# Changing which engines take two of the eight low pieces of the expert weights, and when

## The chip, the cores and the metric

The kernel runs on all 8 cores of one Trainium2 chip, each core with one image of a batch of 8, with nothing exchanged between cores. The metric is the device time of one execution in microseconds, that of the slowest core, as the median of several runs. In the profile PE is TensorE, DVE is VectorE, ACT is ScalarE, POOL is GpSimd and SP is the engine that issues the DMAs.

## The reference

One block of a metaformer on x of shape (8, 256, 32, 32): linear attention over the 1024 positions with a residual, then, token by token, a layer norm and a gated mix of 8 expert matrices with a second residual. Cut to what is computed:

```
x = x + conv_attention(layernorm_over_channels(x))      # 8 heads of 32; Q, K = elu(.) + 1
    KV  = einsum(K, V);  Z = 1 / (Q . sum(K) + eps)
    out = einsum(Q, KV, Z) -> 1x1 conv wo
t = tokens of x                                          # 1024 tokens of 256
n = layernorm(t)
gate = softmax(n @ W_gate + b_gate);  thr = 0.25 * sigmoid(n @ W_thr + b_thr)
w = max(gate - thr, 0);  w = w / sum(w)
t = t + sum_e w[e] * (n @ W_exp[e] + b_exp[e])
```

## The kernel before

Each core holds 1024 tokens as 8 tiles of 128. The order of every engine's work is written out by hand: one function per operation, and for each engine a list of calls at the end of its block. Engines hand over by counting semaphores, and an instruction that waits holds up everything behind it on its engine.

The first stage (up to about 32 us) loads x and the weights, makes the statistics, projects keys and queries, forms the product of keys and values, and mixes it with the output weights. DVE and ACT carry the elementwise work, with GpSimd beside them. The second stage is a loop of 8 steps, one for each tile of tokens. For tile t: `attend(t)` multiplies the queries by the mix, `residual(t)` on DVE adds the input and makes x2, `turn_tokens(t)` transposes x2 on TensorE, ACT rounds it to a high part (`tokens_high`), DVE makes the rest (`tokens_low`), `gate(t)` and four calls of `experts(t, n)` are the wide matmuls, and DVE computes the gate (`gate_logits`, `gate_choice`) and adds the experts up (`add`). `token_power(t)` on ACT and `scale_tokens(t)` on GpSimd give the token's scale `rstd2`, for which `gate_logits(t)` waits.

So as to multiply in three fast passes in place of one slow one, each operand is split: high = rounded value, low = value minus high. The expert weights `we_raw` (256 x 2058) are split in 8 pieces, two halves (k = 0, 1) of four groups of columns:

```
GROUPS = [slice(0, GC + 2 * C)] + [slice(GC + 2 * g * C, GC + 2 * (g + 1) * C) for g in (1, 2, 3)]
PIECES = [(0, 0), (1, 0), (0, 1), (1, 1), (0, 2), (1, 2), (0, 3), (1, 3)]
DVE_PIECES = (0, 2)
```

ACT makes the high part of piece n with `experts_high(n)` (line 484), in the order 0 to 7. The low part, `experts_low(n)`, is one subtraction of two operands that both lie in SBUF, 128x512 (piece 0 and 1: 128x522): on DVE it is line 655, on GpSimd line 350. Before the change DVE takes pieces 0 and 2, and GpSimd takes 1, 3, 4, 5, 6, 7. GpSimd runs `dot_queries(1)` (line 357) between 4 and 5; DVE's `denominator_sums(1)` (line 725) waits for it. TensorE waits for the pieces in `split_ready(g)`, called ahead of `gate(0)`, `experts(0, 0)`, `experts(0, 1)` and `experts(0, 2)` for groups 0 to 3: it counts how many of the pieces up to the last one of group g belong to DVE and how many to GpSimd.

The other lines that the prediction speaks of: DVE 699 `queries_in` (two tiles), 755 `residual`, 761 `mix_low`, 771 `tokens_low`, 780 `gate_logits`, 789 the first operation of `gate_choice`, 818 `add`; ACT 536 `token_power`, 546 the first exponential of `gate_exp`; GpSimd 371 and 373 `scale_tokens`, 394 `add_seventh`; TensorE 936 the body of all wide products, 1062 `turn_tokens`. In the names of the profile `x` is x2, `n_lo` is the low part of the tokens, and `bank` is any PSUM bank.

Of the kernel before, what the change touches and what calls it, by code (L numbers as in the profile page):

```python
# [39 lines left out]

GROUPS = [slice(0, GC + 2 * C)] + [slice(GC + 2 * g * C, GC + 2 * (g + 1) * C) for g in (1, 2, 3)]
PIECES = [(0, 0), (1, 0), (0, 1), (1, 1), (0, 2), (1, 2), (0, 3), (1, 3)]
DVE_PIECES = (0, 2)


def need(engine, semaphore, count):
    if count > 0:
        engine.wait_ge(semaphore, count)
# [6 lines left out]
def pair(p):  # L55
    return slice(2 * p, 2 * p + 2)
# [6 lines left out]
def padded(at):  # L63
    return slice(AHEAD + at.start, AHEAD + at.stop)


def build(nc, x_cm, x_tm, wk, wq, wv, wv_last, wo, b_rows, b_wide, w_gated, b_exp, out):
    ctx = ExitStack()
    with ctx:
# [9 lines left out]
        def f32(ap):  # L79
            return ap.bitcast(F32)  # L80
# [211 lines left out]
        def _(gp):  # L292
# [41 lines left out]
            def value_weights():  # L334
                gp.wait_ge(ld_wv, 16)
                gp.wait_ge(ld_wv_last, 16)
                gp.tensor_tensor(wv_t[:, 0], wv_t[:, 0], wv_rep[:, :], ALU.subtract).then_inc(wv_set, 1)
                gp.tensor_tensor(wv_t[0:P - 1, 1], wv_t[0:P - 1, 1], wv_rep[0:P - 1, :], ALU.subtract).then_inc(wv_set, 1)
# [8 lines left out]
            def experts_low(n):  # L347
                k, cols = PIECES[n][0], padded(GROUPS[PIECES[n][1]])
                gp.wait_ge(we_hi_set, n + 1)
                gp.tensor_tensor(we_lo[:, k, cols], we_raw[:, k, cols], f32(we_hi[:, k, cols]),  # L350
                                 ALU.subtract).then_inc(we_lo_gp, 1)

            def dot_queries(p):
                gp.wait_ge(k_sum_set, 1)
                gp.wait_ge(q_set, p + 1)
                need(gp, den_set, p - 1)
                gp.tensor_tensor(q_dot[:, p % 2], q_o[:, pair(p)], k_sum[:, :].unsqueeze(1).to_broadcast([P, 2, C]),
                                 ALU.mult).then_inc(q_dot_gp, 1)

            def scale_queries(p):  # L360
                gp.wait_ge(z_set, p + 1)
                need(gp, q_turned, p - 1)
                gp.tensor_tensor(heads(qz[:, p % 2]), heads(q_o[:, pair(p)]),
                                 z[:, pair(p)].rearrange("p t h -> p (t h)").unsqueeze(2).to_broadcast([P, 2 * HEADS, HD]),
                                 ALU.mult).then_inc(qz_gp, 1)

            def scale_tokens(t):
                i = t % 4
                gp.wait_ge(power_set, t + 1)
                need(gp, w_scale_set, t - 3)  # L370
                gp.tensor_scalar(var2[:, i:i + 1], power[:, i:i + 1], 1.0 / C, EPS_LN2, ALU.mult, ALU.add).then_inc(rstd2_step, 1)
                gp.wait_ge(rstd2_step, 2 * t + 1)
                gp.tensor_tensor(rstd2[:, i:i + 1], var2[:, i:i + 1], neg_half[:, 0:1], ALU.pow).then_inc(rstd2_step, 1)
# [61 lines left out]
            add_bias(1)  # L435
            value_weights()
            experts_low(1)
            experts_low(3)
            experts_low(4)
            dot_queries(1)  # L440
            experts_low(5)
            experts_low(6)
            experts_low(7)
            scale_tokens(0)
            scale_queries(1)
            scale_tokens(1)
            dot_queries(2)
# [189 lines left out]
        def _(dve):  # L637
# [14 lines left out]
            def experts_low(n):  # L652
                k, cols = PIECES[n][0], padded(GROUPS[PIECES[n][1]])
                dve.wait_ge(we_hi_set, n + 1)
                dve.tensor_tensor(we_lo[:, k, cols], we_raw[:, k, cols], f32(we_hi[:, k, cols]),  # L655
                                  ALU.subtract).then_inc(we_lo_dve, 1)
# [38 lines left out]
            def queries_in(p):  # L695
                dve.wait_ge(q_projected, 2 * p + 2)
                for i in range(2):
                    t, at = 2 * p + i, slice(i * C, (i + 1) * C)
                    dve.scalar_tensor_tensor(q_banks[p][:, at], q_banks[p][:, at], rstd1[:, t:t + 1],  # L699
                                             b_kq1[:, C:2 * C], ALU.mult, ALU.add).then_inc(q_t_set, 1)  # L700
# [7 lines left out]
            def dot_queries(p):  # L708
                dve.wait_ge(q_set, p + 1)
                dve.wait_ge(ksum_done, 1)  # L710
                dve.tensor_tensor(q_dot[:, p % 2], q_o[:, pair(p)], p_ksum.unsqueeze(1).to_broadcast([P, 2, C]),
                                  ALU.mult).then_inc(q_dot_dve, 1)
# [6 lines left out]
            def denominator_sums(p):  # L719
                if p == 0:  # L720
                    dve.wait_ge(q_dot_dve, 1)
                    dve.wait_ge(xk_set, K2)
                else:
                    dve.wait_ge(q_dot_gp, p)
                dve.tensor_reduce(summed(p), heads(q_dot[:, p % 2]), AX.X, ALU.add).then_inc(den_set, 1)  # L725
# [11 lines left out]
            def scale_queries(p):  # L737
                dve.wait_ge(z_set, p + 1)
                dve.tensor_tensor(heads(qz[:, p % 2]), heads(q_o[:, pair(p)]),  # L739
                                  inverse(p).unsqueeze(2).to_broadcast([P, 2 * HEADS, HD]), ALU.mult).then_inc(qz_dve, 1)  # L740
# [6 lines left out]
            def residual(t):  # L747
                dve.wait_ge(attended, t + 1)
                dve.wait_ge(x_res_set, t // 2 + 1)
                if t == 0:  # L750
                    dve.wait_ge(mean1_set, 1)
                need(dve, n_turned, t - 3)
                need(dve, w_stack_step, 3 * (t - 3))
                need(dve, power_set, t - 3)
                dve.scalar_tensor_tensor(x2[:, t % 4], p_o[:, 0:C], mean1[:, t:t + 1], x_res[:, t],  # L755
                                         ALU.subtract, ALU.add).then_inc(x2_set, 1)
                dve.tensor_tensor(w_row[:, t % 4, E:ROWS], mean1[:, t:t + 1], p_o[:, C:C + 1], ALU.subtract).then_inc(x2_set, 1)
# [11 lines left out]
            def tokens_low(t):  # L769
                dve.wait_ge(n2_hi_set, t + 1)  # L770
                dve.tensor_tensor(flat(n2_lo[:, t % 2]), p_tn[:, 0:C], f32(flat(n2_hi[:, t % 2])),  # L771
                                  ALU.subtract).then_inc(n2_lo_set, 1)

            def gate_logits(t):
                i = t % 2
                if t == 0:
                    dve.wait_ge(ld_og, 16)
                dve.wait_ge(gated, t + 1)
                dve.wait_ge(rstd2_step, 2 * t + 2)
                dve.scalar_tensor_tensor(logit[:, i], p_g[:, 0:E + 1], rstd2[:, t % 4:t % 4 + 1], b_g,  # L780
                                         ALU.mult, ALU.add).then_inc(gate_step, 1)
                dve.wait_ge(gate_step, GATE_OPS * t + 1)
                dve.tensor_reduce(neg_max[:, i:i + 1], logit[:, i, 0:E], AX.X, ALU.max, negate=True).then_inc(gate_step, 1)
# [129 lines left out]
            denominator_sums(0)  # L913
            invert_denominators(0)
            scale_queries(0)
            experts_low(2)
            denominator_sums(1)
            queries_in(2)
            invert_denominators(1)
# [1 line left out]
            mix_low()  # L921
            tokens_low(0)
            residual(1)
            queries_in(3)
            gate_logits(0)
            queries_map(2)
# [6 lines left out]
        def _(pe):  # L933
# [141 lines left out]
            def split_ready(g):  # L1075
                done = range(1 + max(n for n in range(len(PIECES)) if PIECES[n][1] == g))
                pe.wait_ge(we_lo_dve, len([n for n in done if n in DVE_PIECES]))
                need(pe, we_lo_gp, len([n for n in done if n not in DVE_PIECES]))

# [181 lines left out]
```

## Time and profile before

| | |
|---|---|
| median of 3 runs | 92.88 us (92.81 to 94.54) |
| the profiled execution's own time | 92.94 us |
| its span, first to last instruction, slowest core | 91.1 us |
| spans of the 8 cores | 90.3 to 91.1 us |
| outside the span (92.94 - 91.1) | 1.84 us |

The span is taken from the core that was slowest in that execution. Times in the rows are counted from the start of its span. A row of the timeline gives start, duration, engine, line, operation, output and inputs, and in brackets how long the engine sat idle ahead of it and who ended the wait. A duration contains whatever holds up an instruction once it has been issued to its engine.

### The profile page before, as it was taken

The numbers are of one execution on the slowest core, as the hardware profiler recorded it, in microseconds if no ns is written. First come the engines' busy times: TensorE is split into PE (matmuls) and PEld (weight loads), VectorE is DVE, ScalarE is ACT, GpSimd is POOL, SyncE is SP. The second block draws the span as 40 slices with busy tenths as digits, with TensorE's granted clock in tenths as the row PEclk, the third lists the DMA queues.
The fourth block names the chain that finished last, engine by engine and source line by source line (L and its number), as shares of the span: only waits on it lengthen the run. The fifth ranks groups of instructions, "written<-read, shape, count | busy, mean of one in ns | idle before, by whom it ended". The sixth has DMA issues, their size and how long they took to land.

```text
span 91.1 us, 1715 instructions; the slowest of 8 cores (90.3 to 91.1 us)
## 1 busy us (share of the span) xinstructions
PE 86.3 (95%) x472; PEld 74.9 (82%) x472; DVE 71.1 (78%) x229; ACT 44.1 (48%) x131; POOL 61.8 (68%) x126
## 2 busy tenths in 40 slices
PE   6969999999999989999999999999999999999970
PEld 6947888888898768898888889889889789888860
DVE  1107797999979998999797989795887776799790
ACT  4200746779898665650745163256084264372200
POOL 6700658899929998940679998689918638649710
PEclk9999999999999999999999999999999999999999
DMA  2799998994000000000000100101000101001011
GB/s 68 205 271 313 276 276 249 316 341 161 0 4 4 0 0 0 0 4 0 7 0 0 58 0 5 53 4 65 0 0 4 54 0 40 18 0 58 7 61 58
DMA packets 4651, 6.78 MB, mean 74 GB/s; under 512 B 705, under 2 KB 2081, under 8 KB 4642
## 3 DMA queue, kind: packets, MB, share of 16 engines
q1 hardware_dynamic: 4640, 6.67, 23.6%
q8 instruction: 4, 0.07, 0.3%
q14 instruction: 5, 0.04, 0.2%
q10 hardware_dynamic: 2, 0.00, 0.0%
HBM read 5.62 MB, written 1.05 MB: 73 GB/s over the span
## 4 chain that ended last, share of the span: by engine, by line
PE 81%; DVE 9%; DMA 5%; issue 1%; SPq 0%; DVEq 0%
PE bank L936 65%; PE bank L998 8%; DMA x_in<-in_x_cm 5%; DVE acc_last L870 2%; PE bank L1062 2%; DVE we_lo L655 2%; PE bank L1035 1%; DVE bank L725 1%; PE bank L1130 1%; PE bank L1011 1%; PE bank L964 1%; PE bank L957 1%; DVE bank L699 1%; DVE qz L739 1%; DVE y L870 1%
## 5 line engine op out<-in xcount | busy, mean ns | idle before, releaser
L936 PE MATMUL bank<-we_hi,n_hi 128*128 128x512 f32 (+2 forms) x82 | 22.5, 356 | 0.0
L936 PE MATMUL bank<-we_hi,n_lo 128*128 128x512 f32 (+2 forms) x82 | 21.8, 347 | 0.0
L936 PE MATMUL bank<-we_lo,n_hi 128*128 128x512 f32 (+2 forms) x82 | 21.6, 344 | 0.0
L936 PEld LDWEIGHTS bank<-we_lo,n_hi 128*128 128x128 f32 x82 | 14.2, 188 | 2.1
L936 PEld LDWEIGHTS bank<-we_hi,n_lo 128*128 128x128 f32 x82 | 14.1, 188 | 2.1 <-DVE n_lo L771 0.2
L818 DVE SCALAR_TENSOR_TENSOR acc<-bank,w_scale,acc 128x256 f32<-128x256 f32 x28 | 13.5, 481 | 0.8 <-PE bank L936 0.4
L936 PEld LDWEIGHTS bank<-we_hi,n_hi 128*128 128x128 f32 x82 | 13.2, 189 | 0.9
L350 POOL TENSOR_TENSOR we_lo<-we_raw,we_hi 128x512 fp32r<-128x512 f32 (+1 forms) x6 | 8.9, 1497 | 1.7 <-ACT we_hi L484 1.7
L536 ACT ACTIVATE square<-x 128x256 f32<-128x256 f32 x8 | 3.3, 418 | 12.7 <-DVE x L755 12.7
L400 POOL TENSOR_TENSOR triple<-bias_sum,x_in 128x256 f32<-128x256 f32 x7 | 5.2, 736 | 5.3 <-ACT x_in L574 5.2
L936 PE MATMUL bank<-q_w,x_in 128*128 128x256 f32 x32 | 7.7, 379 | 0.0
L541 ACT ACTIVATE n_hi<-bank 128x256 fp32r<-128x256 f32 x8 | 3.1, 384 | 9.4 <-PE bank L1062 9.3
L998 PE MATMUL bank<-k_o,n 128*128 128x256 f32 x32 | 7.2, 379 | 0.0
L998 PEld LDWEIGHTS bank<-k_o,n 128*128 128x128 f32 x32 | 6.1, 190 | 0.8
L936 PEld LDWEIGHTS bank<-q_w,x_in 128*128 128x128 f32 x32 | 5.9, 190 | 0.7
L405 POOL TENSOR_TENSOR y<-acc,triple 128x256 f32<-128x256 f32 x7 | 5.2, 736 | 1.0
L388 POOL TENSOR_TENSOR pair_sum<-x_in 128x256 f32<-128x256 f32 x7 | 5.2, 737 | 0.5 <-ACT x_in L557 0.5
L936 PEld LDWEIGHTS bank<-k_w,x_in 128*128 128x128 f32 x24 | 4.6, 190 | 1.0 <-issue 0.5
L320 POOL TENSOR_SCALAR var<-stats 128x2 f32<-128x2 f32 x4 | 0.8, 211 | 6.6 <-DVE stats L664 6.6
L936 PE MATMUL bank<-k_w,x_in 128*128 128x256 f32 x24 | 5.3, 379 | 0.0
L394 POOL TENSOR_TENSOR bias_sum<-pair_sum,x_in 128x256 f32<-128x256 f32 x7 | 5.2, 737 | 0.0
L344 POOL TENSOR_TENSOR x_res<-x_tok,b_og 128x512 f32<-128x512 f32 x4 | 5.1, 1284 | 0.0
(140 smaller groups left out, 193.8 us busy)
## 6 DMA issues: line engine op xcount, KB each, us to landing
we_raw<-in_w_gated SPq DMA_DIRECT2D x4, 512.0 KB, 9.5
x_in<-in_x_cm SPq DMA_DIRECT2D x4, 256.0 KB, 5.1
x_tok<-in_x_tm SPq DMA_DIRECT2D x4, 256.0 KB, 6.6
out_x<-y SPq DMA_DIRECT2D x8, 128.0 KB, 1.8
wkq_t<-in_wk SPq DMA_DIRECT2D x1, 256.0 KB, 2.5
wkq_t<-in_wq SPq DMA_DIRECT2D x1, 256.0 KB, 7.3
wv_t<-in_wv SPq DMA_DIRECT2D x1, 256.0 KB, 7.6
wo_raw<-in_wo SPq DMA_DIRECT2D x1, 256.0 KB, 8.9
```

Source lines behind the costliest of these rows:

```text
L344: gp.tensor_tensor(x_res[:, pair(p)], x_tok[:, pair(p)], b_o.unsqueeze(1).to_broadcast([P, 2, C]), ALU.add).then_inc(x_res_set, 1)
L350: gp.tensor_tensor(we_lo[:, k, cols], we_raw[:, k, cols], f32(we_hi[:, k, cols]), ALU.subtract).then_inc(we_lo_gp, 1)
L388: gp.tensor_tensor(pair_sum[:, :], scaled[:, t % 2, 0], scaled[:, t % 2, 1], ALU.add).then_inc(pair_set, 1)
L394: gp.tensor_tensor(bias_sum[:, :], pair_sum[:, :], scaled7[:, t % 2], ALU.add).then_inc(bias_sum_set, 1)
L400: gp.tensor_tensor(triple[:, :], bias_sum[:, :], b_term[:, t % 2], ALU.add).then_inc(triple_set, 1)
L405: gp.tensor_tensor(y[:, t], acc[:, t % 2], triple[:, :], ALU.add).then_inc(y_set, 1)
L536: act.activation(square[:, :], x2[:, i], ACT.Square, accum_out=power[:, i:i + 1]).then_inc(power_set, 1)
L541: act.activation(flat(n2_hi[:, t % 2]), p_tn[:, 0:C], ACT.Copy).then_inc(n2_hi_set, 1)
L818: dve.scalar_tensor_tensor(acc[:, i], psum, w_scale[:, i, e:e + 1], acc[:, i] if base is None else base, ALU.mult, ALU.add).then_inc(acc_s ...
L870: dve.scalar_tensor_tensor(acc_last[:, :] if to is None else to, source, w_scale[:, i, e:e + 1], acc_last[:, :] if base is None else base, ...
L936: m = pe.matmul(to, a, b, start=first and n == 0, stop=last and n == len(terms) - 1)
L998: last = pe.matmul(xk_banks[c][:, 0:C], n1[:, t, half(c)], k_o[:, t], start=t == 0, stop=t == TILES - 1)
```

## The change

Piece 2 (half 0 of group 1) goes from DVE to GpSimd, where it stands behind piece 1. Piece 6 (half 0 of group 3) goes from GpSimd to DVE, where it stands behind `residual(1)`. On GpSimd `dot_queries(1)` moves from behind piece 4 to behind piece 3, and `scale_tokens(0)` from behind piece 7 to ahead of it. Each engine has as many pieces as before. What TensorE, ACT and SP issue is unchanged, but for the numbers for which `split_ready` waits.

```diff
-DVE_PIECES = (0, 2)
+DVE_PIECES = (0, 6)
...
             value_weights()
             experts_low(1)
+            experts_low(2)
             experts_low(3)
+            dot_queries(1)
             experts_low(4)
-            dot_queries(1)
             experts_low(5)
-            experts_low(6)
+            scale_tokens(0)
             experts_low(7)
-            scale_tokens(0)
             scale_queries(1)
...
             scale_queries(0)
-            experts_low(2)
             denominator_sums(1)
             queries_in(2)
             invert_denominators(1)
...
             residual(1)
+            experts_low(6)
             queries_in(3)
             gate_logits(0)
```

On DVE, at the end of the first stage and at the gate of tile 0 (`we_lo` is the low part of the expert weights):

```order
-L655 TENSOR_TENSOR we_lo<-we_raw,we_hi 128x512
 L725 TENSOR_REDUCE bank<-q_dot 128x16
 L699 SCALAR_TENSOR_TENSOR bank<-bank,rstd,b_kq 128x256 x2
@@ -44,4 +43,5 @@
 L755 SCALAR_TENSOR_TENSOR x<-bank,mean,x_res 128x256
 L757 TENSOR_TENSOR w_row<-mean,bank 128x1
+L655 TENSOR_TENSOR we_lo<-we_raw,we_hi 128x512
 L699 SCALAR_TENSOR_TENSOR bank<-bank,rstd,b_kq 128x256 x2
 L780 SCALAR_TENSOR_TENSOR logit<-bank,rstd,b_og 128x9
```

The piece has left its place ahead of the second denominator and stands between the second residual and the last queries, ahead of the gate's logits.

On GpSimd, from the second and third piece to the scaled queries (`var`, `rstd` are `scale_tokens(0)`, `qz` is `scale_queries(1)`):

```order
 L350 TENSOR_TENSOR we_lo<-we_raw,we_hi 128x512 x2
 L357 TENSOR_TENSOR q_dot<-q_o,k_sum 128x512
-L350 TENSOR_TENSOR we_lo<-we_raw,we_hi 128x512 x3
+L350 TENSOR_TENSOR we_lo<-we_raw,we_hi 128x512 x2
 L371 TENSOR_SCALAR var<-power 128x1
 L373 TENSOR_TENSOR rstd<-var,neg_half 128x1
+L350 TENSOR_TENSOR we_lo<-we_raw,we_hi 128x512
 L363 TENSOR_TENSOR qz<-q_o,z 128x512
```

Three pieces in a row behind `q_dot` have become two, then the scale of tile 0, then one. That piece 2 has come in ahead of piece 3, and piece 4 behind `q_dot`, cannot be seen here, since these rows read alike.

## Rows read from the trace of the kernel before

**Rows 1.** The page: busy time by engine, and TensorE's granted clock in 40 slices.
```profile
PE 86.3 (95%) x472; PEld 74.9 (82%) x472; DVE 71.1 (78%) x229; ACT 44.1 (48%) x131; POOL 61.8 (68%) x126
PEclk9999999999999999999999999999999999999999
```

**Rows 2.** The chain that ended last, in order of time: start, us, what.
```profile
28.66 1.69 DVE we_lo L655
...
32.51 0.42 PE bank L1062 x2
...
44.77 3.96 PE bank L936 x24
...
59.22 3.57 PE bank L936 x24
```

**Rows 3.** Timeline of PE, 30 to 34 us.
```profile
30.11 1.12 PE L936 MATMUL bank<-mix,q_turn 128*128 128x258 f32 x4
31.07 1.02 PE L936 MATMUL bank<-q_w,x_in 128*128 128x256 f32 x4
32.49 0.44 PE L1062 MATMUL bank<-ident,x 128*128 128x128 f32 x2 [0.39 <-DVE w_row L757]
32.76 1.04 PE L936 MATMUL bank<-mix,q_turn 128*128 128x258 f32 x4
```

**Rows 4.** Timeline of DVE, 28 to 36 us.
```profile
28.58 1.77 DVE L655 TENSOR_TENSOR we_lo<-we_raw,we_hi 128x512 fp32r<-128x512 f32 x1
30.27 0.68 DVE L725 TENSOR_REDUCE bank<-q_dot 128x16 f32<-128x512 f32 x1
...
32.01 0.42 DVE L755 SCALAR_TENSOR_TENSOR x<-bank,mean,x_res 128x256 f32<-128x256 f32 x1
...
33.84 0.48 DVE L755 SCALAR_TENSOR_TENSOR x<-bank,mean,x_res 128x256 f32<-128x256 f32 x1
...
34.30 0.88 DVE L699 SCALAR_TENSOR_TENSOR bank<-bank,rstd,b_kq 128x256 f32<-128x256 f32 x2
35.48 0.23 DVE L780 SCALAR_TENSOR_TENSOR logit<-bank,rstd,b_og 128x9 f32<-128x9 f32 x1 [0.30 <-POOL rstd L373]
```

**Rows 5.** Timelines of POOL and DVE where both run pieces, 22 to 31 us.
```profile
22.70 1.76 DVE L655 TENSOR_TENSOR we_lo<-we_raw,we_hi 128x522 fp32r<-128x522 f32 x1
22.61 1.29 POOL L350 TENSOR_TENSOR we_lo<-we_raw,we_hi 128x522 fp32r<-128x522 f32 x1
23.90 1.69 POOL L350 TENSOR_TENSOR we_lo<-we_raw,we_hi 128x512 fp32r<-128x512 f32 x1
...
28.52 1.28 POOL L357 TENSOR_TENSOR q_dot<-q_o,k_sum 128x512 f32<-128x512 f32 x1
29.75 1.73 POOL L350 TENSOR_TENSOR we_lo<-we_raw,we_hi 128x512 fp32r<-128x512 f32 x1
```

**Rows 6.** Timelines of ACT, POOL and DVE, 43 to 45 us.
```profile
43.24 0.42 ACT L536 ACTIVATE square<-x 128x256 f32<-128x256 f32 x1 [3.29 <-DVE x L755]
43.56 0.19 ACT L536 ACTIVATION_READ_ACCUMULATOR square<-x 128x1 f32 x1
44.17 0.20 ACT L546 ACTIVATE thr_exp<-logit 128x1 f32<-128x1 f32 x1
43.84 0.27 POOL L371 TENSOR_SCALAR var<-power 128x1 f32<-128x1 f32 x1 [3.67 <-ACT square L536]
44.70 0.74 POOL L394 TENSOR_TENSOR bias_sum<-pair_sum,x_in 128x256 f32<-128x256 f32 x1
44.40 0.15 DVE L789 TENSOR_SCALAR thr_den<-thr_exp 128x1 f32<-128x1 f32 x1 [0.35 <-ACT thr_exp L546]
```

**Rows 7.** Timelines of DVE and PE, 46.8 to 48.3 us.
```profile
46.89 0.42 DVE L771 TENSOR_TENSOR n_lo<-bank,n_hi 128x256 fp32r<-128x256 f32 x1
47.22 1.00 DVE L818 SCALAR_TENSOR_TENSOR acc<-bank,w_scale,acc 128x256 f32<-128x256 f32 x2
47.36 0.51 PE L936 MATMUL bank<-we_hi,n_lo 128*128 128x266 f32 x2
47.76 0.50 PE L936 MATMUL bank<-we_hi,n_hi 128*128 128x256 f32 x2
```

## The prediction

> **What bounds the kernel now.** I read the page first. TensorE is busy 95% of the span, DVE 78%, GpSimd 68%, and the granted clock is at its upper level in all 40 slices [rows 1]. So time can be saved or lost only where TensorE stands, and the chain of waits says where. The reader is to see two places in it [rows 2]. First, from 28.66 the chain runs over DVE, through the piece that the change takes away (1.69 us of the chain), until TensorE can start the first transposes of tokens at 32.51. From there to the end of the eight steps every link is TensorE. But, second, the stretch of 24 matmuls from 44.77 takes 3.96 us where the same stretch of a later step, from 59.22, takes 3.57: 0.39 us of waiting hides in it, which the list of waits does not name. The timelines show whom it waits for [rows 7]: DVE's low part of the tokens ends at 46.89 + 0.42 = 47.31, and TensorE's pass with it starts at 47.36; the first of DVE's next two additions ends at 47.22 + 0.48 = 47.70 (half the pair), and the matmuls into the bank that it frees start at 47.76. So in step 1 TensorE is running behind DVE, 0.05 us after each of its results.
>
> That is the point of the case. From the gate of tile 0 on, DVE has its work in a row up to step 1, with two idle gaps only: 0.30 us ahead of the logits, for GpSimd's scale [rows 4], and 0.35 us ahead of the choice of step 1, for ACT's exponential [rows 6]. The second gap is no slack: ACT's square starts on DVE's x2, and the exponential comes in turn behind it, so a later DVE makes ACT later by as much. After step 1 nothing catches up, as TensorE has no idle time left. What the change does to the end is therefore what it does to the start of DVE's logits (35.48 now). I call that shift D.
>
> **The change part by part.**
>
> *The piece taken from DVE's first stage.* DVE's piece costs 30.27 - 28.58 = 1.69 us [rows 4]. GpSimd's `q_dot`, for which the next reduction waits, must be early enough. GpSimd's row 23.90 + 1.69 = 25.59 is now piece 2 [rows 5]; piece 3 and `q_dot` follow at 1.29 and 1.28, to 28.16, ahead of DVE's 28.58. (`q_dot` also needs the key sums from ACT; as DVE has time in hand until 31.27, below, it could come 1.3 us later without harm.) So the reduction starts at 28.58, and DVE is ready for residual(0) at 32.01 - 1.69 = 30.32. It can't use all of this: attend(0) ends at 30.11 + 1.12 = 31.23 [rows 3]. Results are taken up about 0.04 later (32.76 + 1.04 = 33.80, and DVE's second residual at 33.84), so residual(0) runs from 31.27 to 31.75, at 0.48 like the one that waited. The reason is new: TensorE in place of DVE, and 0.74 us are won, not 1.69.
>
> *What TensorE gets of it.* It idled 0.39 us ahead of the transposes, so it was free at 32.10 by the row's end. Its matmuls overlap: the row of 1.12 at 30.11 is followed at 31.07, 0.16 before its end. So the transposes start at about 31.94, 0.55 earlier than 32.49 [rows 3]. x2 at 31.75 is in time. attend(1) and its end move with them, and DVE's residual(1) starts at 33.84 - 0.55 = 33.29.
>
> *GpSimd around it.* Piece 5 is now followed by the scale of tile 0. Pieces 4 and 5 end at 28.16 + 2 x 1.29 = 30.74, so the scale waits for ACT. In step 1 ACT's square starts at 43.24 and its accumulator ends at 43.75, 0.51 later; GpSimd's scale starts 0.09 after that, and its next instruction 0.86 after the scale's start (44.70 - 43.84) [rows 6]. From 31.75 + 0.04 this gives 32.30, 32.39 and 33.25: GpSimd starts piece 7 at 33.25. Alone it takes 1.29, to 34.54. The scale itself is ready at 33.25, so the logits' gap of 0.30 us goes.
>
> *The piece put into DVE's row.* It is issued at 33.29 + 0.46 (34.30 - 33.84, [rows 4]) = 33.75, while GpSimd is in piece 7. What it costs there is the main question. The rows show that a subtraction of two SBUF operands on DVE doesn't run beside GpSimd's: the first, issued at 22.70, ends at 24.46, which is 0.56 after GpSimd's instruction ended (22.61 + 1.29 = 23.90); the second, issued at 28.58, ends at 30.35, 0.55 after `q_dot`'s 29.80. Each time GpSimd's next instruction, 1.69 and 1.73 long, has some 0.4 more than the 1.29 of the one ahead [rows 5]. So DVE waits for the whole instruction that is in its way and needs 0.56 after it, and GpSimd's next waits in turn. Here that gives 34.54 + 0.56 = 35.10. DVE's following instruction starts 0.08 before a row's end (30.35 to 30.27), so the last queries start at 35.02 in place of 34.30: +0.72. Their rows end at 34.30 + 0.88 = 35.18 now, and the logits could start at 35.10 but for the gap, so 35.48 - 35.10 = 0.38 comes back. D = 0.72 - 0.38 = +0.34 us.
>
> The Trainium skill's page "SBUF — State Buffer", section "SBUF: two separate sides", states this as an exclusive lock on a pair of ports that DVE (with two SBUF inputs) and GpSimd share, held for the full instruction by whichever starts first. The rows agree, twice. By this rule the piece has no fixed price: its price is what is left of piece 7, which is why the row of 1.77 isn't simply carried over.
>
> *Cover.* Everything else moved is hidden. GpSimd's scaled queries of pair 1 come 0.5 us late through the lock, but ahead of TensorE's use. TensorE enters step 0 half a microsecond early and meets DVE's results D late, so the 0.55 is given back in step 0 (at the low part of the queries for attend(2), then at the low tokens in step 1).
>
> *Sum.* The end moves by D: 92.94 + 0.34 = 93.28 against the profiled execution, which was 0.06 over the median of 92.88; against that 93.2. The bounds of the unknown cost, from the nearest rows: DVE's piece at the least needs the 0.56 (if nothing is in its way), then the last queries start at 33.75 + 0.56 - 0.08 = 34.23, D = -0.07 - 0.38 = -0.45. At the most it is issued as GpSimd's piece starts and costs 1.29 + 0.56: start at 35.52, D = 1.22 - 0.38 = +0.84. I take +0.34, by the computed start of piece 7, and keep both ends.
>
> **The rivals.**
>
> A. *DVE behind a full piece.* If GpSimd starts piece 7 later than 33.25, by x up to 0.50 us, DVE waits x longer and the end moves with it, up to D = +0.84: 93.7 us, slower. It decides as soon as x is over 0.2. Against it: each link of the 33.25 has a row. For it: ACT has its transposes' copy and other work around there, and 1.77 is what both of DVE's pieces cost so far; with 1.69 from issue to issue D is 0.75.
>
> B. *DVE first.* If GpSimd starts piece 7 after 33.75, DVE takes its piece at once and GpSimd waits: D = -0.45, 92.4 us. For it: 0.5 us is a small margin on a chain of ACT and GpSimd. Against it: nothing in the rows delays that chain by so much. The Trainium skill's "VectorE: DVE Perf Modes", section on the TRN2 errata, gives an fp32 subtraction of 512 columns as (512 + 151) / 0.96, 0.69 us; with that in place of 0.56 B would end 0.13 later. No row of before shows such a piece undisturbed.
>
> C. *DVE doesn't bind.* If the wait of 0.39 us in step 1 were not DVE's doing, TensorE would keep its 0.55 and might lose the 0.39 too: -0.94, 91.9 us. Against it: the two starts 0.05 after DVE's results.
>
> A and B lie close together, and GpSimd's spans are rough: a start in the record need not be the start of its reads. The Trainium skill's "Perfetto Trace Analysis", section "GPSIMD Engine Instruction", asks to go by start-to-start spacing there. The 1.29 above is such a spacing (22.61 to 23.90), so the rule leaves the sum as it is, and no row tells the start of the reads apart.
>
> **How the numbers follow.** The forecast (D from +0.15 to +0.55) has 0.55, A (beyond it) 0.20, B (down to -0.45 and what lies between) 0.18, C 0.05, and 0.02 for the rest. The likeliest is 93.2, with a range of its own from 93.0 to 93.4. The range over the cases runs from 92.4 (B) to 93.7 (A), and 0.1 is added at each end, as two of the three runs of before lie 0.07 apart; C is left out. 2% of 92.88 is 1.86 us, about what a measurement of this kernel can tell from no change; no case reaches it. So within 2% has 0.96, and 0.02 stays on each side for what no row shows: a mechanism that would need a wait more than twice as long as any above.
>
> **What would show it right or wrong.** In the profile after: TensorE's transposes at about 31.9 with no wait for DVE; the idle gap ahead of DVE's logits gone; DVE's piece from 33.75 with a duration near 1.35 (35.10 - 33.75), between 0.6 (B) and 1.85 (A); GpSimd's piece 7 from 33.25, and its scaled queries longer than those of the later pairs; the logits at 35.8; the low part of the tokens of step 1 and TensorE's pass behind it 0.34 later than 47.36. If DVE's piece is as short as 0.6, B holds; if the logits are late and the end isn't, DVE wasn't the bound, and the chain of step 1 was read wrongly. If the piece has 1.35 and the end moves by less than D, slack in step 0 or 1 was overlooked.

## The result and the profile after

In the first comparison the kernel after took 93.80 us in the median (7 runs), the kernel before 93.19 (7 runs); the ratio of the two is 1.0079, with a 95% interval from 1.0042 to 1.0116. That is within 2%, and slower. A second comparison with more runs (experiment e1_repeat, below) gave 93.45 us (12 runs) against 93.05 (29 runs), 1.0031 with an interval from 1.0012 to 1.0050. Some executions are slowed by several per cent (99.6 and 102.5 us of after, 103.61 and 103.89 of before); the medians count them, while the ratios and the mean spans below leave them out. By the ratios the change costs 0.73 us in the first comparison and 0.29 in the second.

The profiled execution of after took 93.8 us, with a span of 92.0 us, 0.9 more than before. From the page of after the busy times, and from the list of its cores the mean granted clock of the slowest:

```profile
PE 86.9 (94%) x472; PEld 75.3 (82%) x472; DVE 70.7 (77%) x229; ACT 44.2 (48%) x131; POOL 61.6 (67%) x126
core 6: 92.0 us, clock 1.000
```

Little has moved against [rows 1]: DVE has 0.4 us less in its instructions, and the clock is the same. So the 0.9 us have to be found by place. The chain of waits of after, in order of time (start, us, what):

```profile
2.09 7.33 DMA x_in<-in_x_cm
...
14.98 0.43 PE bank L964 x2
...
34.49 1.27 DVE we_lo L655
...
47.89 0.42 DVE n_lo L771
48.35 1.35 PE bank L936 x8
```

and the links before that answer to the first two:

```profile
1.15 4.53 DMA x_in<-in_x_cm
...
14.26 0.43 PE bank L964 x2
```

Two things are to be seen. First, the load of x on the core that was slowest landed at 2.09 + 7.33 = 9.42, where it had landed at 5.68 before (other links follow there, so not all of this difference reaches the end). Both chains then meet in the same product of TensorE (line 964), at 14.26 before and 14.98 after: 0.72 of the 0.9 us are there already. Nothing in front of 22 us was changed. Second, from DVE's piece on, the chain of after runs over DVE as far as 47.89, the low tokens of step 1, and only then over TensorE, where before it was put down to TensorE from 32.51 on [rows 2].

To part the two, I count from an instruction that lies ahead of every edit in DVE's row, and that waits for TensorE: DVE's mask of the key-value product (line 745, `kv`). Timeline of DVE before, the mask and the last output (the logits between them are in [rows 4]):

```profile
26.41 0.42 DVE L745 TENSOR_TENSOR kv<-bank,mask 128x256 f32<-128x256 f32 x1
88.41 0.48 DVE L870 SCALAR_TENSOR_TENSOR y<-bank,w_scale,acc_last 128x256 f32<-128x256 f32 x1
```

Timeline of DVE after, the same two, with what lies around the moved piece:

```profile
27.13 0.42 DVE L745 TENSOR_TENSOR kv<-bank,mask 128x256 f32<-128x256 f32 x1
...
31.99 0.48 DVE L755 SCALAR_TENSOR_TENSOR x<-bank,mean,x_res 128x256 f32<-128x256 f32 x1 [0.86 <-PE bank L936]
...
33.95 0.48 DVE L755 SCALAR_TENSOR_TENSOR x<-bank,mean,x_res 128x256 f32<-128x256 f32 x1
...
34.41 1.36 DVE L655 TENSOR_TENSOR we_lo<-we_raw,we_hi 128x512 fp32r<-128x512 f32 x1
35.69 0.87 DVE L699 SCALAR_TENSOR_TENSOR bank<-bank,rstd,b_kq 128x256 f32<-128x256 f32 x2
36.48 0.21 DVE L780 SCALAR_TENSOR_TENSOR logit<-bank,rstd,b_og 128x9 f32<-128x9 f32 x1
...
89.41 0.48 DVE L870 SCALAR_TENSOR_TENSOR y<-bank,w_scale,acc_last 128x256 f32<-128x256 f32 x1
```

From the mask to y are 88.41 - 26.41 = 62.00 us before and 89.41 - 27.13 = 62.28 after; over all eight cores it is 62.00 to 62.06 and 62.27 to 62.30. I call this the stretch. The change costs it 0.28 us. The other 27.13 - 26.41 = 0.72 of the profile's difference lie ahead of the mask, and ahead of 14.98 as just seen, and vary from core to core and run to run: the mask starts between 25.59 and 26.41 on the eight cores before, and between 25.66 and 27.13 after. From the mask to the logits are 9.07 us before and 9.35 after, +0.28; from the logits to y 52.93 in both. So the whole cost is there before the logits of tile 0.

Timeline of GpSimd after, around its last piece:

```profile
33.11 0.19 POOL L371 TENSOR_SCALAR var<-power 128x1 f32<-128x1 f32 x1 [1.84 <-ACT square L536]
33.39 0.56 POOL L373 TENSOR_TENSOR rstd<-var,neg_half 128x1 f32<-128x1 f32 x1
33.92 1.31 POOL L350 TENSOR_TENSOR we_lo<-we_raw,we_hi 128x512 fp32r<-128x512 f32 x1
35.18 1.50 POOL L363 TENSOR_TENSOR qz<-q_o,z 128x512 f32<-128x512 f32 x1
```

and timeline of TensorE after, the transposes and its passes with DVE's low parts in steps 0 and 1:

```profile
32.65 0.38 PE L1062 MATMUL bank<-ident,x 128*128 128x128 f32 x2
...
40.43 0.51 PE L936 MATMUL bank<-mix_hi,q_turn_lo 128*128 128x258 f32 x2 [0.46 <-DVE q_turn_lo L766]
...
48.35 0.51 PE L936 MATMUL bank<-we_hi,n_lo 128*128 128x266 f32 x2
```

The transposes no longer wait for DVE, where they waited 0.39 us [rows 3]. TensorE gives the time back at 40.43, where it waits 0.46 us for the low queries, and it starts its pass with the low tokens of step 1 at 48.35, 0.46 after DVE issued them at 47.89, as before (47.36 - 46.89 = 0.47, [rows 7]).

### The profile page after: what moved, and what is told of

Same layout as the page of the kernel before. It is cut to its first block, busy times and chain, and to the rows that moved or that the text cites. A ratio compares the mean times of both kernels' runs of the same rounds, so it can differ in the third digit from the quotient of the medians.

```text
span 92.0 us, 1715 instructions; the slowest of 8 cores (90.6 to 92.0 us)
## 1 busy us (share of the span) xinstructions
PE 86.9 (94%) x472; PEld 75.3 (82%) x472; DVE 70.7 (77%) x229; ACT 44.2 (48%) x131; POOL 61.6 (67%) x126
## 4 chain that ended last, share of the span: by engine, by line
PE 69%; DVE 14%; DMA 8%; issue 3%; SPq 1%; ACT 1%; DVEq 0%
PE bank L936 54%; DMA x_in<-in_x_cm 8%; PE bank L998 8%; DVE acc_last L870 2%; DVE acc L818 2%; PE bank L1062 1%; PE bank L1035 1%; DVE we_lo L655 1%; PE bank L1130 1%; PE bank L1011 1%; PE bank L1020 1%; DVE bank L699 1%; DVE q_o L704 1%; DVE q_turn_lo L766 1%; DVE den L725 1%
## 5 line engine op out<-in xcount | busy, mean ns | idle before, releaser
L350 POOL TENSOR_TENSOR we_lo<-we_raw,we_hi 128x512 fp32r<-128x512 f32 (+1 forms) x6 | 8.1, 1363 | 0.0
L371 POOL TENSOR_SCALAR var<-power 128x1 f32<-128x1 f32 x8 | 1.6, 201 | 6.2 <-ACT square L536 5.7
```

## The experiments

The theory (T1 in the expectations): the end moves by as much as DVE's logits of tile 0, DVE's piece pays for what is left of GpSimd's piece 7, and what the first comparison shows above 0.28 us comes from the start of the execution. The rivals: the change costs the program itself 0.7 us, or delays the first loads each time; the piece has a fixed price; DVE does not set the end. Times are medians; the kernel before ran on the same chip beside each. Where e1 to e4 ran, it took 93.05 us; where e5 to e12 ran, near 96, for a reason given in the last section. So the later kernels are judged by the stretch and its two parts first, and by their time only against before on their chip.

**e1_repeat.** The kernel after, unchanged.

> The changed kernel once more, unchanged. In the two profiles the stretch from the start of DVE's mask of the keys' product (line 745) to the start of the last y (line 870) takes 62.00 us before (88.41 - 26.41) and 62.28 after (89.41 - 27.13), +0.28, and 62.00 to 62.06 against 62.27 to 62.30 over the eight cores. The start of line 745, set by the landing of the first loads, is at 25.59 to 26.41 before and 25.66 to 27.13 after. Theory T1 (the change costs 0.28 us, the rest of the measured +0.7 is the scatter of the first loads on the slowest core): stretch 62.28 again, and the ratio to before comes down to about 1.003. Rival T2 (the change also delays the first loads or something else ahead of line 745): stretch 62.28, and the ratio stays near 1.008, with line 745 late again.

Measured: 93.45 us against 93.05, 1.0031 (1.0012 to 1.0050), that is +0.29 us (+0.11 to +0.47), and a stretch of 62.28 to 62.31 on the eight cores. The program's own cost is again 0.28, and 0.7 us lie outside this interval. The spans of all cores say the same: their mean is 90.99 us against 90.71 of before, +0.28. The mask came between 25.34 and 26.72, so the loads were not late again. What stands above 0.28 in the first comparison did not come back.

**e2_gap.** DVE keeps piece 0 alone. GpSimd takes piece 6 too, in the 1.84 us in which it waits for ACT's square (shown above), ahead of the scale of tile 0.

```diff
-DVE_PIECES = (0, 6)
+DVE_PIECES = (0,)
...
-            experts_low(5)
+            experts_low(5); experts_low(6)
             scale_tokens(0)
...
             residual(1)
-            experts_low(6)
```

> The changed kernel with piece 6 given back to GpSimd, ahead of the scale of tile 0, where GpSimd idled 1.84 us; DVE makes piece 0 only. Lock theory (DVE's piece costs what is left of GpSimd's piece 7 plus 0.56, and DVE's row sets the end): DVE's logits come 1.28 us earlier than in the changed kernel (its piece's 35.69 - 34.41), the stretch from line 745 to the last y falls from 62.28 to about 61.0 (TensorE then has no slack left either), the time to about 92.0 us, some 1% under before. Rival (TensorE and its first wait bind, DVE doesn't): the stretch stays within 0.1 of 62.28. Second rival: GpSimd's longer row delays its scaled queries, for which TensorE's second turn waits (now 37.50): then the stretch is 61.3 to 61.7.

Measured: 92.99 us, 0.9988 (0.9968 to 1.0008) of before. Timelines of GpSimd and DVE of e2_gap, and last TensorE from 30 to 85 us (length, busy time and instructions, granted clock, DMA share, GB/s):

```profile
27.97 3.75 POOL L350 TENSOR_TENSOR we_lo<-we_raw,we_hi 128x512 fp32r<-128x512 f32 x3
32.31 0.19 POOL L371 TENSOR_SCALAR var<-power 128x1 f32<-128x1 f32 x1 [0.59 <-ACT square L536]
...
26.33 0.43 DVE L745 TENSOR_TENSOR kv<-bank,mask 128x256 f32<-128x256 f32 x1
34.40 0.22 DVE L780 SCALAR_TENSOR_TENSOR logit<-bank,rstd,b_og 128x9 f32<-128x9 f32 x1
...
88.11 0.48 DVE L870 SCALAR_TENSOR_TENSOR y<-bank,w_scale,acc_last 128x256 f32<-128x256 f32 x1 [0.44 <-DVE acc_last L870]
...
30.00:85.00 55.00, 55.00 (x320) 1.00 0.05 15
```

GpSimd still waits 0.59 us for ACT, so the piece there costs nothing, and the logits come 8.07 us behind the mask, 1.28 earlier than after. The stretch is 88.11 - 26.33 = 61.78 (61.73 to 61.78 over the cores) and not the 61.0 that I expected. I had not seen two things. One: 0.44 us of idle time ahead of the last y, behind DVE's own additions, which no kernel so far had. The other: with logits this early DVE no longer sets the end alone. TensorE's last steps came 0.87 us earlier than after, not 1.28, and DVE's low queries of step 0 waited 0.23 us for ACT. TensorE itself is busy for 55.00 of the 55.00 us from 30 on, so it waits for nobody, GpSimd's scaled queries (the second rival above) included; in after it is busy for 54.47 of 55 us from 31 on. So the 1.28 are worth about 0.87, and 0.37 of that went to the gap (from the logits to y 53.7 us, where e6 and e12 without it have 53.3); e6, e11 and e12 look into it.

**e3_free.** GpSimd scales the queries of pair 1 and takes piece 7 ahead of the scale of tile 0, so that nothing of it stands in DVE's way at the second residual.

```diff
             experts_low(5)
-            scale_tokens(0)
+            scale_queries(1)
             experts_low(7)
-            scale_queries(1)
+            scale_tokens(0)
```

> The changed kernel, DVE's row unchanged; on GpSimd the scaled queries of pair 1 and piece 7 run ahead of the scale of tile 0, in the idle gap, so that no GpSimd instruction with SBUF operands of some length is under way when DVE's piece 6 is issued. Lock theory: DVE's piece falls from 1.36 us to about 0.69 or less, GpSimd's piece 7 takes longer for DVE's low mix, the logits come 0.7 us earlier, the stretch from line 745 to the last y is about 61.55, 0.5 under before's 62.02. Rival (an instruction of this kind on DVE has its 1.3 to 1.8 us whatever GpSimd does): the piece stays at 1.3 or more, and the stretch at 62.2 or more.

Measured: 92.96 us, 0.9996 (0.9964 to 1.0028), stretch 61.96 to 61.99. Timelines of GpSimd and DVE of e3_free:

```profile
31.58 1.26 POOL L350 TENSOR_TENSOR we_lo<-we_raw,we_hi 128x512 fp32r<-128x512 f32 x1
...
31.80 1.59 DVE L761 TENSOR_TENSOR mix_lo<-mix,mix_hi 128x516 fp32r<-128x516 f32 x1
...
34.10 0.68 DVE L655 TENSOR_TENSOR we_lo<-we_raw,we_hi 128x512 fp32r<-128x512 f32 x1
```

DVE's piece, the same instruction as in after, takes 0.68 us in place of 1.36 where GpSimd runs nothing beside it. But the end moved by 0.31 where I expected 0.73: GpSimd's piece 7 now holds up DVE's `mix_lo`, 1.59 us where it took 0.69 in after. So DVE is held up at another instruction instead. The Trainium skill's "VectorE: DVE Perf Modes", section on the TRN2 errata, has a formula for an fp32 addition of two tensors, (N + 151) / 0.96, which is 691 ns for 512 columns; the 0.68 of this subtraction agrees.

**e4_late1 and e5_late3.** The kernel after with a memset of 128x256 on DVE (an extra instruction, whose result nothing uses) ahead of the low tokens of step 1, or of step 3. Does a later DVE move the end?

```diff
                 if s > 0:
-                    add(s, 1)
+                    add(s, 1); dve.memset(spare[:, :], 0.0) if s == 1 else None
```

> The changed kernel with one more instruction on DVE in step 1, ahead of the low part of the tokens: a memset of 128x256 in a tile that nobody reads, some 0.3 us (DVE's 128x128 takes 0.165). Theory (TensorE runs behind DVE in step 1): the stretch from line 745 to the last y grows by the memset's start-to-start time, to about 62.5. Rival (the 0.39 us in step 1 are not DVE's doing, DVE has slack there): 62.28, unchanged.

> The changed kernel with the same extra memset of 128x256 on DVE, now in step 3 instead of step 1 (in step 1 it moved TensorE's pass with the low tokens by 0.24 us). Theory (TensorE runs behind DVE in step 1 only, and is itself the bound from step 2 on): TensorE's transposes of tokens stay as in the changed kernel to 0.05 us, up to the last step. Rival (DVE binds in every step): they come 0.2 us or more later from step 3 on. The run with the memset in step 1 also had an unexplained gap of 0.24 us ahead of DVE's last instruction but one; if it comes from the number of instructions on DVE's row, it is here too and the last y comes 0.1 to 0.2 late; if not, the stretch is 62.28 to 62.33.

Measured: e4 95.56 us in one run, in which the slowest core had its mask only at 28.26, and a stretch of 62.80 to 62.88 (+0.55 in the middle, where I expected +0.2); e5 96.06 us, one run, against 96.2 of before. Timelines of DVE and TensorE of e4_late1:

```profile
37.61 0.21 DVE L780 SCALAR_TENSOR_TENSOR logit<-bank,rstd,b_og 128x9 f32<-128x9 f32 x1
...
49.10 0.27 DVE L837 MEMSET spare<- 128x256 f32 x1
...
49.70 0.52 PE L936 MATMUL bank<-we_hi,n_lo 128*128 128x266 f32 x2 [0.29 <-DVE n_lo L771]
...
57.39 0.74 POOL L405 TENSOR_TENSOR y<-acc,triple 128x256 f32<-128x256 f32 x1
57.51 0.65 DVE L732 TENSOR_SCALAR den_e<-den 128x16 f32<-128x16 f32 x1
```

TensorE starts its pass 49.70 - 37.61 = 12.09 us behind the logits, where after has 48.35 - 36.48 = 11.87: it is 0.22 later for a memset of 0.27. So in step 1 DVE binds, and rival C of the prediction falls. The rest of the 0.55 has other places. In step 2 `den_e`, an operation with one operand in SBUF, takes 0.65 us beside GpSimd's addition (in before 0.17). Counted from the mask, DVE's row runs 0.21 later than in after up to this operation and over 0.6 later right behind it. TensorE's transposes are 0.20 later for tile 3, ahead of it, 0.41 for tile 4 and 0.37 from there on: 0.16 us more. The last 0.17 are a gap of 0.24 us ahead of DVE's last addition but one, of which more below. In e5, where the memset stands in step 3, TensorE's last turn of weights (line 1121) comes 48.79 to 48.81 us behind the logits, with 48.78 to 48.82 in after and 49.15 to 49.21 in e4: there TensorE binds and DVE has slack. But from the logits to y it has 53.10 to 53.13 in place of 52.93 to 52.96. This too is the gap at the end; both kernels have one instruction more on DVE.

**e6_gap_pad, e11_pad, e12_gap_pad4.** Is the gap a matter of timing or of position (theory F)? e6 is e2 with a tiny memset (128x8) at the start of DVE's row, e12 is e2 with it in step 4, and e11 is the kernel before with it at the start. The page of each run counts DVE's instructions: 229 in before, after, e6 and e12, 228 in e2, 230 in e4, e5, e10 and e11 (the expectations count 40 fewer in each, 188 to 190). Register, branch and semaphore instructions are not in this count.

```diff
-            dve.memset(ones[:, :], 1.0).then_inc(ones_set, 1)
+            dve.memset(ones[:, :], 1.0).then_inc(ones_set, 1); dve.memset(spare[:, 0:8], 0.0)
```

> The kernel in which GpSimd makes piece 6 in its idle gap (e2_gap), with one tiny memset (128x8) more at the start of DVE's row. In e2_gap TensorE's last step began 0.88 us earlier than in the changed kernel, counted from line 745 (57.26 against 58.13), but only 0.53 us were left at the last y, ahead of which DVE sat idle 0.44 us, 0.4 of it after TensorE had ended. Theory F (the gap belongs to a position in DVE's row, which has one instruction less in e2_gap: the row's count makes it): with the count restored to 189 the gap is gone and the stretch from line 745 to the last y is about 61.40, the ratio to before about 0.994. Rival (the gap has to do with times, as that the last step meets something on GpSimd or the stores): it stays, stretch 61.75.

> The kernel before with one tiny memset (128x8) more at the start of DVE's row, which makes 190 rows of it in place of 189; nothing later is changed. Theory F (a gap that goes by the position in DVE's row): from the logits (line 780) to the last y 53.12 us in place of 52.93, with some 0.2 idle ahead of DVE's last instruction but one and TensorE unmoved. Rival (the gaps in the other kernels came from their times, not their counts): 52.93.

> As e6_gap_pad (GpSimd takes pieces 2 to 7 but 6 in its idle gap, one tiny memset of 128x8 on DVE), but the tiny memset stands in step 4, where TensorE binds and DVE waits, not at the start of DVE's row. Theory F (the gap ahead of the last operations belongs to the position of an instruction in DVE's row, so one more instruction anywhere ahead of it moves it): the gap of 0.44 us ahead of the last y that e2_gap had is gone as in e6, logits of tile 0 to y 53.3 us in place of 53.7, stretch from the kv mask to y 61.4 on cores with the full clock, some 0.9 below the change and 0.6 below the kernel before. Rival (the memset at the start helped because it shifted the first stage): e12 keeps the gap, 53.7 and a stretch of 61.75. Time: if the chip grants its full clock in the first third, ratio to before 0.993 (0.990 to 0.997); if the first third is at 0.8 to 0.9, as for e6 and e9, nearer to 0.998.

Timeline of DVE of e11_pad, its end:

```profile
90.78 0.48 DVE L870 SCALAR_TENSOR_TENSOR acc_last<-bank,w_scale,acc_last 128x256 f32<-128x256 f32 x1 [0.24 <-DVE acc_last L870]
```

Timeline of DVE of e12_gap_pad4, core 4:

```profile
28.87 0.42 DVE L745 TENSOR_TENSOR kv<-bank,mask 128x256 f32<-128x256 f32 x1 [0.31 <-PE bank L1011]
36.94 0.22 DVE L780 SCALAR_TENSOR_TENSOR logit<-bank,rstd,b_og 128x9 f32<-128x9 f32 x1
...
90.26 0.48 DVE L870 SCALAR_TENSOR_TENSOR y<-bank,w_scale,acc_last 128x256 f32<-128x256 f32 x1
```

A memset of 0.07 us takes the 0.44 us away, at the start of the row (e6) or in step 4 (e12), and puts 0.24 us, one instruction earlier, into the kernel before (e11). The gap goes by how many instructions stand ahead, and not by when they run. e11's logits to y took 53.12 to 53.15 us on six cores (53.29 and 53.35 on two), some 0.17 over the 52.93 to 53.00 of before; its stretch was 62.00 to 62.04 all the same, on those six, as its logits came 8.87 to 8.90 behind the mask in place of 9.07 (its piece 2 took 1.59 us, not 1.77). In e12 the stretch is 90.26 - 28.87 = 61.39 on this core, 0.61 under before and 0.89 under after; but it runs from 61.37 to 62.10 over the eight cores, and from 61.40 to 61.73 in e6, for a reason that the last section shows. Times: e6 95.24 us (6 runs) against 96.2, 0.9955 (0.9903 to 1.0007); e12 95.62 (12 runs) against 95.69, 0.9971 (0.9936 to 1.0006).

**e9_gap_pad2.** e6 once more, unchanged.

> The same kernel as e6_gap_pad, measured again, for its time on a chip on which the kernel before runs at 93 us (the last one ran it at 96, with TensorE's clock at 0.96 to 0.97 in the mean). Theory (its stretch from line 745 to the last y is 61.40 against 62.02 before, and nothing ahead of line 745 has changed): ratio to before 1 - 0.62 / 93 = 0.993, the time about 92.3 us. Rival (the count of DVE's rows only moves the gap elsewhere): stretch 61.7 or more, ratio 0.997 to 1.0.

Measured: 95.92 us (13 runs) against 95.79, 1.0001 (0.9972 to 1.0030). So none of the three comparisons (e6, e12, e9) shows this version faster than before beyond its interval, though the stretch is shorter. The mean span of the cores is shorter in all three: 92.84 us against 93.12, 93.05 against 93.30, and 93.06 against 93.34. So there is probably a gain, of 0.3 us and not the 0.6 of the best cores; the last section shows one reason.

**e7_delay1 and e8_delay2.** A memset on GpSimd (128x256 or 128x640; extra work that nothing uses) between the scale of tile 0 and piece 7. By the theory the first delays GpSimd within reach of DVE's piece and makes that longer; the second delays it beyond, and more work makes the kernel shorter.

```diff
-            scale_tokens(0)
+            scale_tokens(0); gp.memset(spare[:, 0:256], 0.0)
             experts_low(7)
```

> The changed kernel with one memset of 128x256 (0.31 us on GpSimd) on GpSimd between the scale of tile 0 and piece 7. DVE issues its piece 6 at 0.49 us after GpSimd starts piece 7 (34.41 against 33.92), so GpSimd is still first. Lock theory: piece 7 starts 0.3 later, DVE's piece 6 lasts 0.3 longer (1.36 becomes 1.65), the stretch from line 745 to the last y becomes 62.55 to 62.6. Rival (DVE's piece has a fixed price, or GpSimd's work only takes a share of the bandwidth): the piece stays at 1.36 and the stretch at 62.28.

> The same with a memset of 128x640 (about 0.6 us) in that place: GpSimd's piece 7 would now start 0.1 us after DVE has issued its piece 6. Lock theory (whoever is first keeps the other out for a whole instruction): DVE's piece falls to 0.69, GpSimd's piece 7 lasts 1.7 to 1.9, DVE's logits come 0.67 us earlier than in the changed kernel, and the stretch is about 61.6: more work on GpSimd makes the kernel 0.65 us faster. It may stay a little above that, if the queries' low part or GpSimd's scaled queries (now about 0.5 late) take over. Rival (fixed price or shared bandwidth): the piece stays above 1.2, the stretch at 62.28 or more.

Timelines of GpSimd and DVE of e7_delay1:

```profile
36.34 1.30 POOL L350 TENSOR_TENSOR we_lo<-we_raw,we_hi 128x512 fp32r<-128x512 f32 x1
36.59 1.60 DVE L655 TENSOR_TENSOR we_lo<-we_raw,we_hi 128x512 fp32r<-128x512 f32 x1
...
38.90 0.21 DVE L780 SCALAR_TENSOR_TENSOR logit<-bank,rstd,b_og 128x9 f32<-128x9 f32 x1
```

The same of e8_delay2:

```profile
36.80 0.69 DVE L655 TENSOR_TENSOR we_lo<-we_raw,we_hi 128x512 fp32r<-128x512 f32 x1
36.88 1.76 POOL L350 TENSOR_TENSOR we_lo<-we_raw,we_hi 128x512 fp32r<-128x512 f32 x1
...
38.19 0.22 DVE L780 SCALAR_TENSOR_TENSOR logit<-bank,rstd,b_og 128x9 f32<-128x9 f32 x1
```

In e7 DVE's piece is issued 0.25 us behind GpSimd's, in after 0.49, and takes 1.60 in place of 1.36: the closer it comes behind, the longer it waits. In e8 it is issued 0.08 us ahead, takes 0.69, and GpSimd's takes 1.76. All eight cores of each run show these figures to 0.02. From its issue to the logits are 2.31 us in e7, 2.07 in after, 1.39 in e8: between e7 and e8 0.92 us, for 0.33 us of order. This is the lock: a fixed price is refuted, and so is a bandwidth that the two would share. The stretches are 62.56 to 62.80 in e7 and 61.61 to 62.09 in e8, around the 62.28 of after (62.55 to 62.6 and 61.6 were expected): with more work on GpSimd e8 is the shorter. (Their spread over the cores is the last section's matter again. The times are one run each, 96.56 and 95.76 us against 96.2 of before, and decide nothing.)

**e10_half.** One half of the change on the kernel before: DVE takes piece 6 behind the second residual and keeps piece 2 as well; on GpSimd the scale of tile 0 goes ahead of piece 7.

```diff
-DVE_PIECES = (0, 2)
+DVE_PIECES = (0, 2, 6)
...
             experts_low(5)
-            experts_low(6)
-            experts_low(7)
             scale_tokens(0)
+            experts_low(7)
...
             residual(1)
+            experts_low(6)
```

> The kernel before with one half of the change alone: DVE takes piece 6 behind the second residual, GpSimd runs the scale of tile 0 ahead of piece 7, but DVE keeps piece 2 where it was, ahead of the second denominator. Lock theory: residual(0) stays at 5.60 us after line 745, so GpSimd starts piece 7 at about 7.5 after it, DVE issues piece 6 at 7.89 and has it at 7.5 + 1.29 + 0.56 = 9.35; the logits come at about 10.1 instead of 9.07, the last y at 62.0 + 1.0 = 63.0, plus 0.19 for the row count of 190. Together with e2_gap (the other half, logits at 8.07) this splits the change's +0.28 at the logits into a gain of 1.0 and a loss of 1.28. Rival (the halves hide one another's cost): logits within 0.5 of 9.07.

Measured: 96.62 us, one run, against 95.79. Timeline of DVE of e10_half:

```profile
29.09 0.42 DVE L745 TENSOR_TENSOR kv<-bank,mask 128x256 f32<-128x256 f32 x1 [0.31 <-PE bank L1011]
...
31.26 1.60 DVE L655 TENSOR_TENSOR we_lo<-we_raw,we_hi 128x512 fp32r<-128x512 f32 x1
...
36.81 1.41 DVE L655 TENSOR_TENSOR we_lo<-we_raw,we_hi 128x512 fp32r<-128x512 f32 x1
38.15 0.87 DVE L699 SCALAR_TENSOR_TENSOR bank<-bank,rstd,b_kq 128x256 f32<-128x256 f32 x2
38.93 0.21 DVE L780 SCALAR_TENSOR_TENSOR logit<-bank,rstd,b_og 128x9 f32<-128x9 f32 x1
```

The logits come 38.93 - 29.09 = 9.84 us behind the mask, where before has 9.07: this half loses 0.77, and I had expected 1.0. Piece 2 took 1.60 here and not 1.77 (-0.17), the added piece costs 38.15 - 36.81 = 1.34, and the wait ahead of the logits goes: the last queries take 1.18 us to the logits in before (35.48 - 34.30, [rows 4]) and 0.78 here, -0.40. That makes +0.77. The stretch is 62.93 to 62.99. The other half is the step from before to e2, which takes both pieces off DVE: the place of the moved piece comes 7.89 us behind the mask in before and 7.28 in after and e2 (34.41 - 27.13), -0.61, and the same wait goes, -0.39: -1.00. The halves together would be -0.23, and the change has +0.28. The wait can be won only once, and it is in both; that is 0.40 of the difference of 0.51, and the shorter piece 2, less 0.06 of the added one (1.34 against 1.28), is the rest.

## Why the prediction was right and wrong

It said 93.2 us, +0.34 for the program. Taking off the 0.72 by which the mask is late in after, its steps compare as follows:

| step | forecast | measured, less 0.72 |
|---|---|---|
| residual(0) starts | 31.27 | 31.27 |
| transposes of tile 0 | 31.94 | 31.93 |
| residual(1) | 33.29 | 33.23 |
| GpSimd's piece 7 | 33.25 | 33.20 |
| DVE's piece issued | 33.75 | 33.69 |
| its duration | 1.35 | 1.36 |
| last queries | 35.02 | 34.97 |
| logits | 35.82 | 35.76 |
| y (88.41 + D) | 88.75 | 88.69 |

The steps inside the program held: the reduction in front of the residual gave TensorE its wait back, GpSimd's piece 7 locked DVE's for what was left of it, the gap ahead of the logits went, and steps 0 and 1 gave TensorE's half microsecond back. Of the rivals, A (further behind in GpSimd's piece) did not come about in after but shows in part in e7, B (DVE first) shows in e8, and C fell by e4. For B the prediction took 0.56 us for a free piece; e3 and e8 have 0.68 and 0.69, so B would have ended 0.13 later than it said.

Two terms were mis-sized. The small one: residual(1) came 0.06 us earlier, since TensorE started the mix of the second residual 0.22 us behind the transposes in place of 0.27 [rows 3], and D was 0.28 and not 0.34. The one that counts is in the step *Sum*, and there the prediction failed: it put D on top of the profiled execution of before and took what lies ahead of the mask as fixed, and the range left 0.1 us for it because two runs lay 0.07 apart. But on the core that was slowest in the profile of after the mask came 0.72 us later. So the first comparison showed +0.73 by its ratio (+0.61 between the medians) where +0.34 was forecast, and the program made 0.28 of it. That 93.80 stands at the very edge of the range, which went up to 93.8, is luck: this end of the range was there for rival A, which did not come about. That the remainder comes from the start of the execution is shown for the two profiled executions (0.72 ahead of the mask and ahead of 14.98). It is supported by e1 (+0.29 by the ratio, +0.28 in the mean span, for the same kernel) and by e4, whose mask came 1.1 us later still on one core. The spans say where it sits: in the first comparison the slowest core of after stood at 91.86 us in the mean of five runs and the mean core at 91.11, in e1 at 91.50 and 90.99. So it was more a slowest core far behind the others than all of them late, and the metric takes the slowest. Why the first comparison drew such executions of after stays open; its interval (1.0042 at the least, +0.39 us) and that of e1 (at most +0.47) meet only in a narrow band above 0.28.

## What to carry to other kernels

Before giving DVE and GpSimd subtractions of SBUF operands at the same time, look at which of them is issued first: such an operation of DVE that fell within a GpSimd instruction paid for the rest of it, so its price here ran from 0.69 to 1.60 us for 0.33 us of order, and the cheapest place for such work is the idle gap of GpSimd itself. Moving work from ahead of one wait to ahead of the next only helps if the second engine has slack there; here DVE had none up to step 1. And a forecast of a few tenths of a microsecond must count from a point behind the loads, and leave room for their scatter in the total.

## What the hardware showed that I had not expected

**A gap by position.** DVE idles 0.44 us (e2) or 0.24 us (e4, e5, e10, e11) near the end of its row with nothing to wait for. One tiny instruction at the start of the row or in step 4 shifts it to another instruction or away. All kernels with 229 instructions in which DVE binds (before, after, e1, e3, e7, e8) have 52.93 to 53.00 us from the logits to y; e5, e10 and e11, with 230, have some 0.17 more on most cores. What makes the gap stays open: no run separated it.

**The lock reaches further.** In e4 an operation with one SBUF operand and 16 columns took 0.65 us in place of 0.17: it was issued at 57.51, within GpSimd's addition, and ended at 58.16, 0.03 behind the addition's end at 58.13. That it was the lock is read from these two rows alone. The Trainium skill's "SBUF — State Buffer", section "SBUF: two separate sides", names such a lock for operations of DVE in a fast mode as well as for those with two SBUF inputs, which fits this row.

**A limited clock on some chips.** Two chips (those of e5 to e12) granted TensorE less in the first third of the execution. Busy time and clock of TensorE in stretches of e12_gap_pad4, core 1 (stretch, its length, busy time and instructions, granted clock, DMA share, GB/s):

```profile
12.00:13.00 1.00, 1.00 (x6) 1.00 0.87 285
...
14.00:15.00 1.00, 1.00 (x5) 0.81 0.79 206
...
24.00:26.00 2.00, 2.00 (x9) 0.81 0.00 0
...
34.00:36.00 2.00, 2.00 (x12) 1.00 0.00 0
```

TensorE was busy throughout on every side of the fall and of the rise, so it did not fall for want of work; 0.81 lies between the two levels of 1.2 and 2.4 GHz. The chip of e1 to e4 granted 1.00 from 14 to 32 us on every core, with TensorE busy for 18 of 18 us in after's repetition. In the profiles the mask came at 27.7 to 29.7 us (up to 30.9 in the slowest, e9's) in place of 25.3 to 27.1 (28.3 once, in e4), which is most of the 2.7 us between 93.05 and 95.7. It also bears on the versions without a piece on DVE. In before DVE is the later of the two at the logits, and a slower TensorE is hidden: e11 has 8.87 to 8.90 on all eight cores, of which two had their full clock back only by 33 us and six by 30. In e12 they go with the clock: on the four cores of one die (cores 4 to 7), where the clock was back at 1.00 by 30 us, they come 8.07 to 8.16 us behind the mask, on the four of the other, where it was back only by 33, 8.63 to 8.80. So core 1, the slowest, has a stretch of 91.62 - 29.68 = 61.94 us, only 0.06 under the 62.00 that before has on a chip with the full clock, and the shorter stretch hardly shows in the times, which go by the slowest core. The Trainium skill's "TensorE: Matmul & The Clock Gate", section "Seeing it yourself", describes a limit on the current that takes a whole die to 13/16 of the clock, 0.81, and holds it while the load lasts. The level agrees; but here the clock rose again between 28 and 34 us with TensorE as busy as before, and stayed at 1.00 to the end. Whether e12 is faster than before on a chip with the full clock was not run.
